# Two-sided smoothing by one scan over another, and three reorderings, in a two-layer kernel on one core

**Trace summary.** One profiled execution on the slowest core, in us unless ns is written; L12 is line 12 of the kernel. 1 busy time (PEld: TensorE's weight loads), 2 busy tenths in 40 slices (PEclk: granted clock), 3 DMA queues, 4 the chain that ended last, 5 costly groups with the idle time before them and its releaser, 6 DMA issues.

```text
span 756.9 us, 14140 instructions
## 1 busy us (share of the span) xinstructions
PE 586.2 (77%) x5819; PEld 444.4 (59%) x5822; DVE 422.6 (56%) x606; ACT 347.6 (46%) x727; POOL 150.2 (20%) x117
## 2 busy tenths in 40 slices
PE   0275967678967764568999999987569999999990
PEld 0143645544645651345564566647569999999980
DVE  5989999869998446774855535434612121111114
ACT  5865766437756504754567564563212222222210
POOL 1000000000000125721019565220022222222210
PEclk9985677685588987997999999989569999999996
DMA  9400000000000000000000000000379888888805
GB/s 353 137 1 1 1 1 1 1 1 0 1 2 29 2 0 0 1 1 1 1 3 3 3 3 2 2 2 3 125 312 343 311 333 322 318 340 311 338 33 173
DMA packets 18415, 72.17 MB, mean 95 GB/s; under 512 B 4464, under 2 KB 9712, under 8 KB 14640
## 3 DMA queue, kind: packets, MB, share of 16 engines
q1 hardware_dynamic: 16144, 65.24, 23.5%
q0 software_dynamic: 2208, 6.03, 2.1%
HBM read 66.16 MB, written 5.11 MB: 94 GB/s over the span
## 4 chain that ended last, share of the span: by engine, by line
PE 57%; DVE 29%; ACT 7%; issue 3%; DMA 2%; POOL 2%; SPq 0%; DVEq 0%; POOLq 0%; ACTq 0%
PE PS L1307 46%; DVE arena L858 4%; DVE arena L860 4%; DVE nmx L949 3%; PE PS L1360 1%; PE PS L1345 1%; ACT arena L564 1%; PE PS L1550 1%; DVE arena L1053 1%; POOL arena L390 1%; DVE arena L1297 1%; DVE R L876 1%; DVE arena L869 1%; DVE arena L873 1%; DVE arena L868 1%
## 5 line engine op out<-in xcount | busy, mean ns | idle before, releaser
L1307 PE MATMUL PS<-arena 128*128 128x128 f32 (+5 forms) x1681 | 198.4, 293 | 25.8 <-DVE arena L1053 16.2
L1307 PEld LDWEIGHTS PS<-arena 128*128 128x128 f32 (+3 forms) x1684 | 165.3, 172 | 51.5 <-issue 33.8
L564 ACT ACTIVATE arena<-PS,nmx 128x128 f32<-128x128 f32 (+1 forms) x128 | 52.1, 419 | 71.0 <-DVE nmx L949 71.0
L1282 DVE TENSOR_TENSOR R<-arena,PS 128x128 f32<-128x128 f32 x23 | 6.6, 288 | 134.7 <-ACT arena L801 134.7
L1307 PE MATMUL PS<-arena,R 128*128 128x256 f32 x276 | 63.5, 380 | 0.6 <-ACT arena L807 0.6
L1360 PE MATMUL PS<-ident,arena 128*128 128x128 f32 x192 | 39.7, 365 | 30.8 <-ACT arena L551 28.7
L1307 PEld LDWEIGHTS PS<-arena,R 128*128 128x128 f32 x276 | 50.6, 190 | 6.9 <-issue 0.9
L1360 PEld LDWEIGHTS PS<-ident,arena 128*128 128x128 f32 x192 | 31.3, 191 | 38.1 <-ACT arena L564 28.4
L370 POOL TENSOR_SCALAR arena<-ident,gcol 128x128 f32<-128x128 f32 x4 | 2.4, 619 | 242.5 <-DMA gcol<-in_gcol 242.5
L456 POOL DMA_INDIRECT ypair<-arena,oid x23 | 22.8, 990 | 135.9 <-ACT arena L807 135.9
L430 POOL TENSOR_TENSOR arena<-arena 128x1024 f32<-128x1024 f32 x16 | 37.8, 2368 | 40.8 <-DVE arena L1137 32.7
(11 more groups left out here) (264 smaller groups left out, 1134.8 us busy)
## 6 DMA issues: line engine op xcount, KB each, us to landing
arena<-in_moe SPq DMA_DIRECT2D x23, 1408.0 KB, 6.7
arena<-in_moe SPq DMA_DIRECT2D x23, 768.0 KB, 8.4
arena<-ypair SPq DMA_DIRECT2D x4, 512.0 KB, 5.5
inproj<-in_inproj SPq DMA_DIRECT2D x1, 1344.0 KB, 10.4
arena<-in_fT SPq DMA_DIRECT2D x1, 1024.0 KB, 5.0
xT<-in_xT SPq DMA_DIRECT2D x1, 1024.0 KB, 5.6
R<-in_w1T SPq DMA_DIRECT2D x1, 1024.0 KB, 7.6
R<-in_w2T SPq DMA_DIRECT2D x1, 1024.0 KB, 9.6
```

Of the source, the lines that this page charges most:

```text
L564: sc.activation(pr[u % 2][:, j, 0:n], PS[:, 2 * (u % 2) + j // 2, (j % 2) * 256:(j % 2) * 256 + n], ACT.Exp, bias=nmx[:, u % 2, j:j + 1], ...
L1307: last = mm(dst, l, r, start=(n == 0), stop=(n == len(pairs) - 1))
```

**Timings so far.**

| what | us |
|---|---|
| median of three runs (755.74 to 756.81) | 756.43 |
| the profiled execution, its own time | 758.69 |
| its span | 756.9 |
| attention, 56 to 257: span; PE, DVE, ACT busy | 201; 149.7, 174.2, 122.1 |
| start of the ternary layer, 257 to 290: PE, DVE, ACT busy | 20.7, 18.8, 5.6 |
| ternary tiles, 290 to 343: span; PE, DVE, ACT busy | 53; 30.1, 39.2, 35.5 |
| SSD projections, 343 to 400: span; PE, DVE, ACT busy | 57; 55.2, 36.6, 29.5 |
| end, 735 to 757: PE, DVE, ACT busy | 2.4, 7.8, 0.4 |

**Reference program.**

```python
decay = exp(-exp(w)) * (0.5 + 0.5 * tf)          # per channel and sequence
ek, ekv = exp(min(k, 30)), exp(min(k, 30)) * v   # k and v are the same side input
nf, df = scan(a = a * decay + ekv), scan(b = b * decay + ek)     # forward in time
nb, db = the same scans, backward in time
num = nf + nb - ekv + euk * v;  den = df + db - ek + euk         # euk = exp(min(u + k, 30))
gate = sigmoid(r) * num / max(den, 1e-8) * (0.8 + 0.2 * tf)      # r is x
...
# ternary layer: y = act_quant(rmsnorm(x, g)) @ ternary(w).T; h = silu(y1) * y2; out = y3(h)
# act_quant scales each token by 127 / max|x|, rounds, and divides again
# SSD: proj = x @ in_proj.T (gate, convolution inputs, steps dt) ...
# experts: out = sum over two chosen experts of weight * expert(x)
```

**Modification.** The forward and the backward scan of one input become a scan over a scan: ScalarE first multiplies the input by `dq`, which is (1 - decay)(1 + decay), the forward scan runs over that, its last column of each sequence is divided by `dq`, and the backward scan runs in place over the forward one. The result is the two-sided sum, the token itself counted once, so the two adds go. Some buffers move. In the ternary layer both `scale_rows` stand ahead of the first products, and `scales3` stands after the next tile's products. Half of the step and first convolution projections stand between the last two tiles of the ternary layer. `diag` is computed on GpSimd. The last loads come in quarters, half of them from ScalarE's queue, and ScalarE scales the second row.

```diff
+            done(v.tensor_scalar(omd[:], dec[:], -1.0, 1.0, ALU.mult, ALU.add))
+            done(v.scalar_tensor_tensor(dq[:], dec[:], 1.0, omd[:], ALU.add, ALU.mult))
+            done(v.tensor_scalar(dq[:], dq[:], 1e-12, None, ALU.max), "dve_dec")
+            done(v.reciprocal(rdq[:], dq[:]))
...
+            def scaled_inputs(i, w):
+                m, c = divmod(i, 2)
+                src, dst, name = ((ek, ekq, "act_ekq"), (ekv, ekvq, "act_ekvq"))[w]
...
+                for n in range(4):
+                    ct, b = divmod(n, 2)
+                    sc.activation(dst[:, n * T:(n + 1) * T], src[:, c, n * T:(n + 1) * T], ACT.Copy,
+                                  scale=dq[:, m, ct, 2 * c + b:2 * c + b + 1]).then_inc(S[name], 1)
...
             bonus(1)
+            scaled_inputs(1, 1)
             act.wait_ge(ld["attn"], 48)
...
             def gate_part(n):                                   # ScalarE
                 i, k = 1 + n // FRAME, n % FRAME
+                if k == 0 and i < 7:
+                    scaled_inputs(i + 1, 0)
+                if k == 4 and i < 7:
+                    scaled_inputs(i + 1, 1)
...
             def gate_step(i, k):                                # VectorE
                 if k in (1, 2):
                     dve.wait_ge(S["act_decay"], 4 * (i + 1))
-                    fwd, bwd = (df, db) if k == 1 else (nf, nb)
-                    done(v.tensor_tensor_scan(fwd, dmat[:, 0:N], src[:, c, :], 0.0, ALU.mult, ALU.add))
-                    done(v.memset(bwd[:, N - 1:N], 0.0))
-                    done(v.tensor_tensor_scan(bwd[:, 0:N - 1][:, ::-1], src[:, c, 1:N][:, ::-1], dmat[:, 1:N][:, ::-1], 0.0,
-                                              ALU.add, ALU.mult), "dve_scan")
+                    dve.wait_ge(S[name], 4 * (i + 1))
+                    done(v.tensor_tensor_scan(y, dmat[:, 0:N], x, 0.0, ALU.mult, ALU.add))
+                    ends = y.rearrange("p (a b t) -> p a b t", a=CT, b=2)[:, :, :, T - 1]
+                    done(v.tensor_tensor(ends, ends, rdq[:, m, :, 2 * c:2 * c + 2], ALU.mult))
+                    done(v.tensor_tensor_scan(y[:, 0:N - 1][:, ::-1], dmat[:, 1:N][:, ::-1], y[:, 0:N - 1][:, ::-1], y[:, N - 1:N],
+                                              ALU.mult, ALU.add), "dve_scan")
                 if k == 0:
                     dve.wait_ge(S["act_euk"], CT * (i + 1))
-                    done(v.scalar_tensor_tensor(df, g, E30, df, ALU.min, ALU.add))
-                    done(v.tensor_tensor(df, df, db, ALU.add), "dve_den")
+                    done(v.scalar_tensor_tensor(df, g, E30, df, ALU.min, ALU.add), "dve_den")
                 if k == 3:
                     done(v.scalar_tensor_tensor(g, g, E30, fc[:, c, :], ALU.min, ALU.mult))
-                    done(v.tensor_tensor(nf, nf, nb, ALU.add))
                     done(v.tensor_tensor(nf, nf, g, ALU.add), "dve_num")
...
+            denominators(1)                                     # VectorE, start of the ternary layer
             quantised(0)
-            denominators(1)
             quantised(1)
...
+                if s % 2 and 0 <= s // 2 - 1 < NT // 2:         # after products(s)
+                    scales3(s // 2 - 1)
...
-                if s % 2 == 0 and 0 <= s // 2 - 1 < NT // 2:    # at the end of the step
-                    scales3(s // 2 - 1)
-                if s == 12:
+                if s == 11:
                     gate(2, 0)
...
             scale_rows(0)                                       # TensorE
-            pe.wait_ge(S["dve_peak"], 4)
+            scale_rows(1)
             pe.wait_ge(S["dve_tern"], 3)
             hidden(0)
-            scale_rows(1)
             for s in range(NT + 6):
...
                 if 0 <= s - 5 < NT:
                     down(s - 5)
+                if s == NT + 4:
+                    steps_in(0)
+                    conv_half(0, 0)
             pe.wait_ge(S["dve_A"], 6)
-            for i in range(NT):
-                last = acc(PS[:, 0, i * SH:(i + 1) * SH], ...)
+            steps_in(1)
...
-                done(v.tensor_scalar(diag[:, k, :], ident[:], dskip[:, k:k + 1], None, ALU.mult))   # VectorE
+                last = pool.tensor_scalar(diag[:, k, :], ident[:], dskip[:, k:k + 1], None, ALU.mult)
...
+            for q in range(4):                                  # SyncE; ScalarE loads rows_of(1, q) alike
+                sp.dma_start(y01[:, 0, 2 * q:2 * q + 2, :], rows_of(0, q)).then_inc(ld_y[q], 16)
...
+                sc.activation(yw[:, i, :], y01[:, 1, i, :], ACT.Copy, scale=wt[:, 1, i:i + 1]).then_inc(S["act_yw"], 1)
...
+            for q in range(4):                                  # VectorE
+                dve.wait_ge(ld_y[q], 32)
+                for i in (2 * q, 2 * q + 1):
+                    done(v.scalar_tensor_tensor(xtok[:, i, :], y01[:, 0, i, :], wt[:, 0, i:i + 1], xtok[:, i, :], ALU.mult, ALU.add))
+                dve.wait_ge(S["act_yw"], 2 * q + 2)
+                two = slice(2 * q, 2 * q + 2)
+                done(v.tensor_tensor(xtok[:, two, :], xtok[:, two, :], yw[:, two, :], ALU.add), "dve_out")
```

More of the change, by code:

```diff
@@ L102, in build @@
         ew = sb("ewx", [P, 4, CT])
-        dec = sb("dec", [P, 4, CT, B])
+        dec, omd, dq, rdq = (sb(n, [P, 4, CT, B]) for n in ("dec", "omd", "dq", "rdq"))
         wabs = sb("wabs", [P, 3])
@@ L122, in build @@
         fT, fc, ek, ekv = halves(0), halves(2), halves(4), halves(6)
-        sums = [arena[:, w:w + K] for w in range(8 * K, 13 * K, K)]
+        sums = [arena[:, w:w + K] for w in range(8 * K, 12 * K, K)]
+        ekq, ekvq = arena[:, 12 * K:13 * K], sb("ekvq", [P, N])
         tiny = sb("tiny", [P, 2])
@@ L193, in build @@
         rsb, btok, gm = pair(28 * K + 768, P), pair(29 * K, P), pair(29 * K + 256, Q)
-        diag = arena[:, 29 * K + 512:30 * K].rearrange("p (k n) -> p k n", k=XT)
+        diag = ekvq[:, 0:XT * P].rearrange("p (k n) -> p k n", k=XT)
         anegb = sb("anegb", [P, SH])
@@ L221, in build @@
         tokv = spent_gate[:, 1024:1024 + 2 * NT * BLK].bitcast(BF).rearrange("p (s i v b) -> p s i v b", s=2, i=NT, v=2)
-        y01 = [arena[:, NT * D * s:NT * D * (s + 1)].rearrange("p (i n) -> p i n", i=NT) for s in range(2)]
+        y01 = arena[:, 0:2 * NT * D].rearrange("p (s i n) -> p s i n", s=2, i=NT)
+        yw = arena[:, 2 * NT * D:3 * NT * D].rearrange("p (i n) -> p i n", i=NT)
         biota = sb("biota", [P, BLK])
@@ L230, in build @@
         lg = sb("lg", [P, NT, NE])
-        top = sb("top", [P, NT, NE])
+        top = dmats[1][:, 512:512 + NT * NE].rearrange("p (i e) -> p i e", i=NT)
         tix = sb("tix", [P, NT, NE], U32)
-        tixf = sb("tixf", [P, NT, NE])
-        oh = sb("oh", [P, 2, NT, NE])
+        tixf = dmats[1][:, 576:576 + NT * NE].rearrange("p (i e) -> p i e", i=NT)
+        oh = dmats[1][:, 384:384 + 2 * NT * NE].rearrange("p (s i e) -> p s i e", s=2, i=NT)
         mb = sb("mb", [P, NT, NE], BF)
-        pick = sb("pick", [P, 2, NT, NE])
+        pick = dmats[1][:, 256:256 + 2 * NT * NE].rearrange("p (s i e) -> p s i e", s=2, i=NT)
         rnk = sb("rnk", [P, 2, NT])
@@ L242, in build @@
         wt = sb("wt", [P, 2, NT])
-        here = sb("here", [P, 2, NT, BLK])
+        here = dmats[0][:, 0:2 * NT * BLK].rearrange("p (s i b) -> p s i b", s=2, i=NT)
         nblk = sb("nblk", [P, NE])
@@ L246, in build @@
         bst = sb("bst", [P, NE])
-        ble = sb("ble", [P, BLK, NE])
+        ble = dmats[1][:, 0:BLK * NE].rearrange("p (b e) -> p b e", b=BLK)
         tabf = sb("tabf", [P, BLK])
@@ L265, in build @@
         ld_dn = [sem(f"ld_dn{i}") for i in range(RING)]
-        ld_y = [sem(f"ld_y{i}") for i in range(2)]
+        ld_y = [sem(f"ld_y{i}") for i in range(4)]
         st_row = sem("st_row")
@@ L276, in build @@
             pe_y act_y dve_tokv pe_ids dve_gid dve_out pe_up pe_w act_w dve_xdt dve_xw pe_s act_s act_xbd pe_t
-            act_hgt act_rs dve_dec act_decay pool_pad dve_rinv pe_r act_rT dve_num act_sq dve_hqt dve_iden dve_msq
-            dve_peak pe_rows pe_ss pool_diag pool_osc pool_osc3 pool_root pool_root3""".split()
+            act_hgt act_rs dve_dec act_decay pool_pad dve_rinv pe_r act_rT dve_num act_ekq act_ekvq act_sq act_yw
+            dve_hqt dve_iden dve_msq dve_peak pe_rows pe_ss pool_diag pool_osc pool_root""".split()
         S = {n: sem(n) for n in NAMES}
@@ L289, in chained, with rows_of @@
             return done
+        def rows_of(s, q):
+            return ypair[N * s + 2 * P * q:N * s + 2 * P * (q + 1), :].rearrange("(i p) n -> p i n", p=P)
         block = ctx.enter_context(nc.Block())
@@ L345, in _ @@
             sp.wait_ge(st_y, 16 * BLK)
[L346 to L350, removed]
+            for q in range(4):
+                sp.dma_start(y01[:, 0, 2 * q:2 * q + 2, :], rows_of(0, q)).then_inc(ld_y[q], 16)
             for i in range(0, NT, 2):
-                sp.wait_ge(S["dve_out"], i + 2)
+                sp.wait_ge(S["dve_out"], i // 2 + 1)
```

(85 more changed lines are left out.)

**Forecast.** VectorE was taken to bound most attention tiles, the loop from maxima over exponentials to transposes the rest. Terms -5.5 - 6.5 - 0.5 + 0.5 - 4 = -16 gave 740.4 us, between 731 and 749.

**Outcome.** New time over old: 0.9749, so faster.

The changed kernel takes 736.9 us (median of 4 runs, 735.4 to 737.84), the kernel before 756.09 us. The ratio is 0.9749, with a 95% interval of 0.9734 to 0.9765. The profiled execution of after took 735.4 us and its span is 733.6 us. The profiled execution of before was 2.6 us longer than its median and that of after 1.5 us shorter than its own, so the two spans lie 23.3 us apart where the medians lie 19.2 us apart. The kernels of the experiments were timed in other groups, each beside the kernel before (756.13 or 756.83 us there), so a difference to the kernel after is given at the medians and, where it is small, also by the ratios to the kernel before.

The account below looks back on a forecast made before the run.

Parts of the forecast that it names:

- the loads at the end: At the kernel's end, quartered loads over two queues and ScalarE doing half the scaling let VectorE's sums run under the loads: -4 us.
- Scale rows ahead: Start of the ternary layer: with second scale rows ahead of the first products, both VectorE quantisations follow each other: -6.5 us.
- The end of the ternary layer: Projections moved up save 5.4 us, but delay the last tile's transpose on TensorE by nearly as much: +0.5 us.
- Attention: Seven gates inside attention save VectorE 14 us; half counted, less 1.5 us for later queries: -5.5 us.
- later queries: In attention, scaled copies on ScalarE stand ahead of some first queries; 1.5 us taken off the gain.
- ScalarE as the limit: Attention tiles: 64 scaled copies of 0.513 us, 33 us, make ScalarE the limit; about 759 us; slower given 0.03.
- The first gate: First smoothing gate: saves two adds but waits for new decay factors and the scaled input: 0 us.
- The later scales: Inside the tiles of the ternary layer, the later scales gain: -0.5 us.

**Why the prediction was right, and which step was wrong.**

The forecast was 740.4 us with 731 to 749 us; the kernel took 736.9 us against 756.1 us before. The main cause of the gain is reordering, not the arithmetic of the gates: with the old gates put back and all else kept the kernel took 740.55 us against 756.83 us, so the rest of the change gives 16.3 us and the new gates 3.7 us more (2.3 us by the ratios to the kernel before, 0.9779 and 0.9749). That the sum lies 3.5 us from the measured time is in part luck: the head start (a part of the SSD projections moved ahead of the last transpose of the ternary layer) was forecast about 2 to 4 us too small, the gates 1 to 3 us and the loads at the end 1 to 2 us too large, and some microseconds of the gain belong to no term. The largest part that was timed alone in the kernel before is the move of the second scale rows ahead of the first ternary products: put into the kernel before with nothing else, it gave 750.25 us against 756.13 us.

- **Scale rows ahead, forecast -6.5 us: right.** VectorE no longer waits 6.19 us between its two quantisations, and the ternary layer of the kernel with this alone is 6.85 us shorter, 5.9 us at the medians. Nothing behind gave it back.
- **The end of the ternary layer, forecast +0.5 us: the step that failed.** Half of the step products (the projections that give the SSD block its step sizes) and half of one convolution input move ahead of the last transpose of the ternary layer. I priced them at 5.4 us in both places, and so let the delay of that transpose eat what was saved. I had also counted two 512-column products where four records move. In the new place the moved work takes 3.5 us, 1.90 us of it the step products; in the kernel before, behind the wait for the gate, half of the step products took 3.53 us and the next four 512-column records 3.61 us. The head start delays the gate by 2.83 us and shortens the projections by 6.55 us; that is 3.7 us in the traces, and without it the kernel took 740.29 us, 3.4 us more at the median (1.9 us by the ratios, whose intervals overlap). What I took for a fixed price was one at half of the clock: in the kernel before TensorE had idled 3.15 us for the gate ahead of these products, and the granted clock of that window is 0.50 (the lower of its two levels, 1.2 GHz), while it is 1.00 (2.4 GHz) in the stream of the last tiles. The Trainium skill ("TensorE: Matmul & The Clock Gate", section "What's actually happening") says that the throttled clock is the default and activity releases it; the two windows, 0.50 and 1.00, agree. The half clock does not always come right behind the wait: with the old gates put back, the half of the step products that stayed took 1.97 us at 0.96 behind the same wait of 3.15 us, and the products behind it ran at 0.50. Why it differs is open.
- **Attention, forecast -5.5 us: the right way, the size uncertain.** In the traces VectorE is busy for 14.9 us less and the stage is 7.7 us shorter. That is the half that I counted, but not because half of the adds were hidden: from the first score maxima to the last it is 10.5 us, and 2.7 us go back between the last maxima and the first peak products, with or without the copies on ScalarE. The 1.5 us that I took off for later queries did not appear (the first maxima come 0.3 us earlier). But timed, the gates are worth 4.4 us alone in the kernel before and 2.3 to 3.7 us in the full change. For the full change the traces show where the rest went: with the new gates instead of the old the attention stage is 7.5 us shorter, but the projections are 1.1 us, the experts 1.4 us and the end 0.8 us longer, though their programs are the same, and the spans lie 4.6 us apart. Some tiles wait for TensorE, and one such tile took 6.6 or 7.9 us at granted clocks of 0.73 and 0.60 with the same work. That the unprofiled runs of the kernel with the gates alone lose some 3 us of its 7.2 in this way would fit, but no trace of those runs shows it.
- **ScalarE as the limit, the way to a slower kernel: it does not happen.** Without its 64 copies, of 27.4 us in all, the kernel took 739.43 us, which is not less than 736.9 us. The gates of that kernel lack a factor, so only its time is compared.
- **The first gate, forecast 0: right.** Its first gate product on VectorE comes at 32.62 us instead of 32.27 us.
- **The later scales, forecast -0.5 us: right in size, but not timed alone.** These scales, of the third ternary product, now stand behind the next tile's products. The two stages that hold the ternary layer and the projections are 105.53 us with the scale rows alone and 104.95 us with everything but the head start: the ternary layer is 1.45 us shorter, the projections 0.87 us longer. A gain was eaten: one multiply of 128x2 of these scales, elsewhere 0.18 us, took 2.30 us in the changed kernel, from 0.07 us behind the start of a product of GpSimd to 0.03 us behind its end, and it stands on the chain that ended last. This occurs in every one of the five traces with the scales in the new place and in none of the others. The Trainium skill ("SBUF — State Buffer", section "Who interferes with whom") says that the pair of ports that VectorE in a two-port mode shares with GpSimd is an exclusive lock, held by whoever issues first for the whole instruction; the times agree, and that this multiply ran in such a mode is not shown.
- **The loads at the end, forecast -4 us: the right way, too large.** The first sum starts 3.7 us after the first load is issued instead of 5.45 us, but in the trace the sums of the third quarter start 2.7 us after those of the second, and VectorE waits 0.98 us for it. The end of the span is 1.9 us shorter, and 2.6 to 3.0 us in four other kernels with the same loads.

Open: of the 16.3 us of the other parts, the scale rows (5.9), the head start (1.9 to 3.7), the end (1.9 to 3.0) and the scales (0.6) make 10 to 13. Some 3 to 6 us are not assigned. The SSD block is 157.2 to 157.5 us in the four traces with the head start and 158.6 to 159.4 us in the four without, which may be some of them. Without the head start this block falls behind the full change at two places of the same program: by 0.89 us at a gap of TensorE that waits for nothing the profile shows (1.96 against 1.07 us), and by 0.87 us in a stretch at a granted clock of 0.79 against 0.89. Why a stage far behind the move changes so stays open.

**What to carry to other kernels.**

Read the granted clock beside the duration before you move work of TensorE: the same products cost 1.90 us in a running stream and 3.65 us behind a wait in this kernel, so moving work out of that place saved more (6.55 us) than it delayed the chain that ends the wait (2.83 us). It is no fixed price: in a variant they took 1.97 us behind the same wait. Where an engine's program is ordered by hand, first look for a wait on work that only stands behind something else in another engine's order (here 6.19 us): moving it cost nothing that the traces show and was kept in full. A stage's saving in one profile is not the saving of the kernel where the next limit is an engine whose clock changes from run to run: time the part alone.

**What the runs showed of the hardware that was not expected.**

Two operations of 1.225 us put back into each half gate cost 11 us at the median, some three times what the new gates are worth over the old. The new form with these two operations took 7.3 us more than the old form (747.86 against 740.55 us); its small products, 2.7 us in all, and first maxima 2.2 us later fit a part of that. Taking 64 copies off ScalarE made the kernel 2.5 us longer at the median, with TensorE at 0.60 instead of 0.73 of its clock in a tile, and why the clock fell there is open. And a multiply of two columns took as long as GpSimd's product of 1024 that it met, 2.30 against 2.34 us.
